# DMA transposes for the second batch's queries, centring moved to DVE, early column sums on GpSimd

## The diff under test

- Query tiles 4 to 7 (the second batch) are transposed by a DMA from SBUF to SBUF, straight into their final place, so that neither TensorE nor DVE handles them. SyncE issues them, among its stores. The rows to be transposed now lie in two of the four landing buffers of the context.
- Tile 0 is loaded, counted, quantised, centred and transposed in two halves of 512 columns.
- DVE centres all eight pieces of the first context (before, GpSimd took pieces 1, 3 and 5). GpSimd adds up pieces 0 to 5, and the column sums become six matmuls where they were 16.
- TensorE starts with 12 matmuls on a matrix of ones, whose results are not used.
- The scalars are loaded by ScalarE's queue; the second normalisation and the correction of x work in halves; the last store goes out in two quarters; the lists of all engines and of the loads are put in another order.

```diff
+        XQ_BY_DMA = (4, 5, 6, 7)
+        CORR_FIRST = (3, 4, 5, 6, 7)
...
-        BY_POOL = (1, 3, 5)
+        BY_POOL = ()
+        SUMMED = 6
...
+        def xq_rows(t):
+            j = t % TB
+            return raw[:, 2 + j // 2, :].bitcast(F16)[:, (j % 2) * D:(j % 2 + 1) * D]
...
+        def wait_xq_t(eng, t):
+            if t in XQ_BY_DMA:
+                eng.wait_ge(xq_t_in[t], 16)
+            else:
+                eng.wait_ge(xq_t_ready, 2 * (t + 1 - sum(i < t for i in XQ_BY_DMA)))
...
+            def load_x_half(h):
+                sl = slice(h * 512, (h + 1) * 512)
+                sp.dma_start(x_sb[:, 0, sl], x[0, 0:P, sl]).then_inc(x_in[0] if h else x0_half, 16)
...
+            def transpose_rows(t):
+                sp.wait_ge(xq_rows_ready, 2 * (t + 1))
+                sp.wait_ge(att_done[t - TB], NH)
+                sp.dma_start_transpose(xq_t[:, t % TB, :, :], xq_rows(t)).then_inc(xq_t_in[t], 16)
...
+            def store_last(q):
+                sp.wait_ge(final_done, NH * (T - 1) + q)
+                sl = slice(q * 256, (q + 1) * 256)
+                sp.dma_start(out[B - 1, (TB - 1) * P:TB * P, sl], x_sb[:, (T - 1) % XS, sl]).then_inc(out_done, 16)
...
             store(0, 0)
             store(0, 1)
+            load_x(7)
+            transpose_rows(4)
             store(1, 0)
-            load_x(7)
             store(1, 1)
             store(2, 0)
+            transpose_rows(5)
+            transpose_rows(6)
             store(2, 1)
             store(3, 0)
             store(3, 1)
+            transpose_rows(7)
...
+            store_last(2)
+            store_last(3)
+            sp.wait_ge(out_done, 16 * (NH * XS + 1))
...
+            def sum_early(c):
+                wait_centred(pool, c)
+                if c >= 2:
+                    pool.wait_ge(early_sums, c - 1)
+                nc.gpsimd.tensor_tensor(ctx_colsum[:, :], ctx_q[:, 0, :] if c == 1 else ctx_colsum[:, :],
+                                        ctx_q[:, c, :], ALU.add).then_inc(early_sums, 1)
...
-            rsqrt(0)
-            rsqrt(1)
-            centre_ctx(1)
-            centre_ctx(3)
-            rsqrt(2)
-            centre_ctx(5)
-            rsqrt(3)
+            ln1_rsqrt(0)
+            ln1_rsqrt(1)
+            ln1_rsqrt(2)
+            sum_early(1)
+            sum_early(2)
+            ln1_rsqrt(3)
+            sum_early(3)
+            sum_early(4)
+            sum_early(5)
...
+            def final_last(q):
+                dve.wait_ge(p2_done, NH * T)
+                sl = x_sb[:, (T - 1) % XS, q * 256:(q + 1) * 256]
+                nc.vector.scalar_tensor_tensor(out=sl, in0=base_acc(T - 1)[1][:, (q - 2) * 256:(q - 1) * 256],
+                                               scalar=th[:, 1:2], in1=sl, op0=ALU.mult,
+                                               op1=ALU.add).then_inc(final_done, 1)
...
+            def warm_up(count):
+                pe.wait_ge(x0_half, 16)
+                for _ in range(count):
+                    nc.tensor.matmul(acc[1][1][:, :].rearrange("p (j r) -> p j r", r=P), ones16[:, :],
+                                     ones16[:, :].unsqueeze(1).to_broadcast([P, 4, P]), start=True, stop=True)
...
             def column_sum_step(k):
-                wait_centred(pe, k)
+                if k >= SUMMED:
+                    wait_centred(pe, k)
+                else:
+                    pe.wait_ge(early_sums, SUMMED - 1)
+                rhs = ctx_q[:, k, :] if k >= SUMMED else ctx_colsum[:, :]
                 for n in range(NH):
-                    mm = nc.tensor.matmul(pair[n][:, :], ones16[:, :], ctx_q[:, k, n * 512:(n + 1) * 512],
-                                          start=(k == 0), stop=(k == K - 1))
-                    if k == K - 1:
+                    mm = nc.tensor.matmul(pair[n][:, :], ones16[:, :], rhs[:, n * 512:(n + 1) * 512],
+                                          start=(k == SUMMED), stop=(k == (K - 1 if not SUMMED else SUMMED - 1)))
+                    if k == (K - 1 if not SUMMED else SUMMED - 1):
                         mm.then_inc(c_ps, 1)
...
+            warm_up(12)
+            transpose_xq(0, 0)
+            transpose_xq(0, 1)
             attend_step(0, 0)
             attend_step(0, 1)
             attend_step(0, 2)
             transpose_xq(1)
-            column_sum_step(2)
-            column_sum_step(3)
+            attend_step(0, 3)
             attend_step(1, 0)
             attend_step(1, 1)
             attend_step(1, 2)
-            attend_step(0, 3)
-            attend_step(0, 4)
-            column_sum_step(4)
+            transpose_xq(2)
             attend_step(1, 3)
             attend_step(1, 4)
+            attend_step(0, 4)
+            attend_step(1, 5)
             attend_step(0, 5)
             attend_step(0, 6)
-            attend_step(1, 5)
+            column_sum_step(6)
             attend_step(0, 7)
-            transpose_xq(2)
+            column_sum_step(7)
             column_sum_step(5)
-            column_sum_step(6)
-            column_sum_step(7)
+            transpose_xq(3)
             attend_step(1, 6)
-            transpose_xq(3)
             attend_half(2, 0, 0)
+            attend_half(3, 0, 0)
+            attend_step(1, 7)
             attend_half(2, 0, 1)
+            attend_half(3, 0, 1)
...
             lora_up(2, 1)
-            transpose_xq(6)
-            base(3, 0, halfk, K)
+            lora_up(3, 0)
             attend_half(4, 0, 0)
+            base(3, 1, 0, halfk)
             attend_half(4, 0, 1)
             attend_half(4, 1, 0)
-            lora_up(3, 0)
             attend_half(4, 1, 1)
-            base(3, 1, 0, halfk)
             base(3, 1, halfk, K)
+            lora_up(3, 1)
             attend_half(5, 0, 0)
-            lora_up(3, 1)
-            attend_half(6, 0, 0)
-            transpose_xq(7)
             attend_half(5, 0, 1)
             attend_half(5, 1, 0)
+            attend_half(6, 0, 0)
+            attend_half(5, 1, 1)
             transpose_xhat(4, 0)
-            attend_half(5, 1, 1)
             attend_half(6, 0, 1)
-            transpose_xhat(4, 1)
             attend_half(6, 1, 0)
-            attend_half(6, 1, 1)
             attend_half(7, 0, 0)
             attend_half(7, 0, 1)
+            transpose_xhat(4, 1)
             attend_half(7, 1, 0)
             attend_half(7, 1, 1)
+            attend_half(6, 1, 1)
...
```

More of the change, by code:

```diff
@@ L149, in gated_block @@
         gsteps = sem("gsteps")
[L150 to L154, removed]
+        x0_half = sem("x0_half")
+        ln1_sums = sem("ln1_sums")
+        ln1_mv = sem("ln1_mv")
+        ln1_var = sem("ln1_var")
+        ln1_rstd = sem("ln1_rstd")
+        ln2_sums = sem("ln2_sums")
+        ln2_mv = sem("ln2_mv")
+        ln2_var = sem("ln2_var")
+        ln2_rstd = sem("ln2_rstd")
         coef_ready = sem("coef_ready")
@@ L159, in gated_block @@
         xq_t_ready = sem("xq_t_ready")
+        xq_t_in = [sem(f"xq_t_in{t}") for t in range(T)]
         ctx_u8_ready = sem("ctx_u8_ready")
@@ L162, in gated_block @@
         ctx_q_pool = sem("ctx_q_pool")
+        early_sums = sem("early_sums")
         colsum_done = sem("colsum_done")
@@ L209, in gated_block, with part @@
         W_PIECES = NH * W_HALF
[L212 to L216, removed]
+        WHOLE = (slice(0, D), 2)
+        def part(h):
+            return WHOLE if h is None else (slice(h * 512, (h + 1) * 512), 1)
+        XQ_BY_DMA = (4, 5, 6, 7)
+        CORR_FIRST = (3, 4, 5, 6, 7)
         def parts_until(t, h):
@@ L240, in piece_raw, with wait_rows_taken @@
             return pieces[i][3]
+        def wait_xq_t(eng, t):
[3 more added lines that the diff above has]
+                eng.wait_ge(xq_t_ready, 2 * (t + 1 - sum(i < t for i in XQ_BY_DMA)))
+        def wait_rows_taken(eng, t):
+            if t in XQ_BY_DMA:
+                eng.wait_ge(xq_t_in[t], 16)
+            else:
+                eng.wait_ge(xq_tr, 2 * (t + 1 - sum(i < t for i in XQ_BY_DMA)))
         pair = (misc, t_ps)
@@ L287, in store @@
                              x_sb[:, t % XS, sl]).then_inc(out_done if t >= T - XS else slot_stored[t], 16)
-            sp.dma_start(par[:, :], scalars.broadcast_to([P, 6])).then_inc(par_in, 16)
-            load_x(0)
+            def store_last(q):
+                sp.wait_ge(final_done, NH * (T - 1) + q)
+                sl = slice(q * 256, (q + 1) * 256)
+                sp.dma_start(out[B - 1, (TB - 1) * P:TB * P, sl], x_sb[:, (T - 1) % XS, sl]).then_inc(out_done, 16)
+            load_x_half(0)
+            load_x_half(1)
             load_x(1)
             load_ctx(0)
+            load_router()
+            load_x(2)
             load_ctx(1)
             load_ctx(2)
-            load_router()
+            load_x(3)
             load_ctx(3)
-            load_x(2)
+            load_ctx(4)
             load_ctx(5)
-            load_ctx(4)
-            load_x(3)
             load_ctx(6)
             load_ctx(7)
-            load_piece(11)
```

(211 more changed lines are left out.)

334 lines of the change are left out of this document (157 added, 177 removed).

## What the kernel has to compute

```python
# x (2, 512, 1024); ctx (2, 1024, 1024); W (1024, 1024); A (8, 16, 1024); B (8, 1024, 16)
q1 = fake_quant(layernorm(x)); q2 = fake_quant(ctx)          # (round(v/s + z) - z) * s, 0..255
x = x + tanh(g_xattn) * (q1 @ q2)
h = layernorm(x)
routing = softmax(h[:, 179:-1].mean(1) @ router_W.T + router_b)
t = einsum('bsd,erd->bser', h, A)
lora = einsum('bser,eor,be->bso', t, B, routing) * 2.0
return x + tanh(g_ffn) * (h @ W.T + b + lora)
```

## Where the time went without the edit

| what | before |
|---|---|
| time, median of 3 | 178.53 us |
| the profiled execution | 178.2 us |
| its span | 176.2 us |
| PE busy | 158.1 us (90%) |
| DVE busy | 112.4 us (64%) |
| ACT busy | 66.7 us (38%) |
| POOL busy | 61.6 us (35%) |
| PE idle, waiting for DVE's centred pieces | 11.0 us, then 0.5 us |

### Its profile

One profiled execution on the slowest core, in us unless ns is written; L12 is line 12 of the kernel. 1 busy time (PEld: TensorE's weight loads), 2 busy tenths in 40 slices (PEclk: granted clock), 3 DMA queues, 4 the chain that ended last, 5 costly groups with the idle time before them and its releaser, 6 DMA issues.

```text
span 176.2 us, 2234 instructions
## 1 busy us (share of the span) xinstructions
PE 158.1 (90%) x790; PEld 114.9 (65%) x790; DVE 112.4 (64%) x209; ACT 66.7 (38%) x87; POOL 61.6 (35%) x51
## 2 busy tenths in 40 slices
PE   0049899879999996999999999999999999999992
PEld 0023354457888875888775855488887788888881
DVE  0868999598699796895088987994953234100311
ACT  3097985777997859932110202022020000000000
POOL 2143457699599499500001024110790000000000
PEclk9999999999999999999999999999999999999999
DMA  3999999994085050171030100000000003200031
GB/s 68 412 366 411 375 392 389 390 405 139 0 276 206 26 212 0 68 233 60 0 119 2 60 29 34 0 0 4 0 0 0 0 0 141 100 0 0 18 149 71
DMA packets 10619, 22.71 MB, mean 129 GB/s; under 512 B 2034, under 2 KB 3058, under 8 KB 10610
## 3 DMA queue, kind: packets, MB, share of 16 engines
q1 hardware_dynamic: 10610, 22.58, 35.1%
HBM read 18.39 MB, written 4.19 MB: 128 GB/s over the span
## 4 chain that ended last, share of the span: by engine, by line
PE 60%; DVE 1%; issue 0%; DVEq 0%; ACT 0%
PE acc L993 15%; PE acc L995 14%; PE acc L994 14%; PE acc L957 8%; PE tr L988 2%; PE t_ps L993 1%; PE tr L924 1%; PE acc L1021 1%; PE t_ps L994 1%; PE t_ps L995 1%; DVE route_row L720 1%; DVE x_sb L742 0%; PE misc L1062 0%; PE misc L1056 0%; PE misc L975 0%; PE t_ps L975 0%
## 5 line engine op out<-in xcount | busy, mean ns | idle before, releaser
L993 PE MATMUL acc<-w_hi,xt_hi 128*128 128x512 f32 x96 | 38.0, 396 | 0.0
L995 PE MATMUL acc<-w_hi,xt_lo 128*128 128x512 f32 x96 | 37.4, 390 | 0.0
L994 PE MATMUL acc<-w_lo,xt_hi 128*128 128x512 f32 x96 | 37.4, 389 | 0.0
L742 DVE SCALAR_TENSOR_TENSOR x_sb<-acc,th,x_sb 128x512 f32<-128x512 f32 x16 | 11.7, 748 | 31.7 <-PE acc L995 31.7
L364 POOL TENSOR_TENSOR rstd<-var_eps,neg_half 128x1 f32<-128x1 f32 x16 | 9.7, 611 | 56.7 <-DVE var_eps L591 32.5
L374 POOL TENSOR_TENSOR w_lo<-w_land,w_hi 128x1024 fp32r<-128x1024 f32 x8 | 22.4, 2816 | 2.9 <-ACT w_hi L461 2.9
L586 DVE BATCH_NORM_STATS2 stats<-x_sb 128x6 f32<-128x512 f32 x32 | 20.5, 681 | 2.0 <-DMA x_sb<-x 2.0
L382 POOL TENSOR_TENSOR x_sb<-x_sb,gbias 128x1024 f32<-128x1024 f32 x8 | 19.9, 2498 | 5.4 <-DVE xhat L682 2.8
L995 PEld LDWEIGHTS acc<-w_hi,xt_lo 128*128 128x128 f32 x96 | 18.0, 188 | 3.8
L993 PEld LDWEIGHTS acc<-w_hi,xt_hi 128*128 128x128 f32 x96 | 18.0, 188 | 3.7
L994 PEld LDWEIGHTS acc<-w_lo,xt_hi 128*128 128x128 f32 x96 | 18.1, 188 | 3.6
(11 more groups left out here) (96 smaller groups left out, 245.7 us busy)
## 6 DMA issues: line engine op xcount, KB each, us to landing
x_sb<-x SPq DMA_DIRECT2D x8, 512.0 KB, 6.7
w_land<-ctx SPq DMA_DIRECT2D x8, 512.0 KB, 7.9
w_land<-w_t SPq DMA_DIRECT2D x8, 512.0 KB, 10.9
raw<-ctx SPq DMA_DIRECT2D x8, 512.0 KB, 5.3
out<-x_sb SPq DMA_DIRECT2D x16, 256.0 KB, 2.1
b_land<-b_t SPq DMA_DIRECT2D x2, 256.0 KB, 10.2
a_land<-a_t SPq DMA_DIRECT2D x2, 256.0 KB, 12.0
gbias<-bias SPq DMA_DIRECT2D x1, 512.0 KB, 13.9
```

Of the source, the lines that this page charges most:

```text
L742: nc.vector.scalar_tensor_tensor(out=sl, in0=base_acc(t)[n][:, :], scalar=th[:, 1:2], in1=sl, op0=ALU.mult, op1=ALU.add).then_inc(final_do ...
L993: nc.tensor.matmul(dst, lhs_hi, rhs_hi, start=first, stop=False)
L994: nc.tensor.matmul(dst, lhs_hi, rhs_lo, start=False, stop=False)
L995: return nc.tensor.matmul(dst, lhs_lo, rhs_hi, start=False, stop=last)
```

## A guess before measuring

TensorE was taken to bound the kernel; 1.8 us (late transposes) + 2.6 us (early work) + 0.4 us (end) = 4.8 us gained, so about 173.7 us from 178.53, range 169.5 to 178.5 us.

## Measured

The edit cost 4.8% of the run time.

The changed kernel took 186.83 us (median of 4 runs, 185.43 to 187.48), the kernel before 178.04 us in the same measurement. The ratio is 1.048 (95% interval 1.039 to 1.057): 8.8 us slower. The profiled execution took 187.4 us with a span of 185.6 us, against 178.2 and 176.2.

A forecast was written before the change was run, and what follows sets the result against it.

The forecast's parts named there:

- the early term: In TensorE's early list: 2.6 us gain counted, under half of 5.6 us saved by column sums, first transpose and warm-up.
- 5.6 early microseconds: Early in TensorE's list: 2.2 us from ten column-sum matmuls, about 1.4 us from an earlier query transpose, some 2 us from warm-up.
- The condition the forecast had set: In TensorE's early list: work removed counts only as far as the context pieces and DVE keep up; no size of its own.
- The first query transpose: At 12.04 us on TensorE: should come about 1.4 us earlier, with tile 0 in halves and no column sum before it.
- the slow spell: TensorE's first matmuls show 0.59 us, start 0.39 apart, later ones need 0.38 and 0.22; warm-up should take this, some 2 us.
- Column sums: First batch on TensorE: ten column-sum matmuls go, at a spacing of 0.22 us, 2.2 us before the early discount.
- Late transposes: Second batch: four tile transposes of 0.45 us each leave TensorE, counting in full for 1.8 us.
- The end: Last DVE pass and store: two quarters should give about 0.4 us of the 0.75 us pass.
- The rival: DMA transposes queued among stores land 2.1 us late each, losing 8.4 us, about 182 us; slower by over 1% had 0.10.
- the 0.10: Whole kernel: the chance given to a result slower by over 1%.

## Looking back

### Why the prediction was wrong

The forecast was 173.7 us (169.5 to 178.5) with 0.78 for faster; the time was 186.83 us, 4.8% slower.

**The main cause.** GpSimd adds up six centred pieces in five passes of 2.1 to 2.6 us. While one of them runs, several kinds of DVE's passes from SBUF to SBUF stand still: a centring (the pass that turns a piece of the context into f16) that takes 0.69 us shows 2.37, a pass on one column 2.07 instead of 0.15, and it ends with the GpSimd pass, within 0.02 us (the centring, which still has its own work to do, 0.54 us after it). That took 8.0 us from DVE in the stage in which TensorE waits for DVE. GpSimd's next passes, the low parts of W, which both kernels have, came behind the additions and held three more DVE passes for 5.9 us, where before the same point of the kernel before they lengthened none; the first transpose of the second stage came 12.5 us late. In the kernel before, with DVE centring all eight pieces, adding these five passes, whose result nobody read, raised the time from 177.74 to 189.92 us, with 13.2 us of held DVE passes and that transpose 12.3 us late. Taking them out of the changed kernel brought it from 186.83 us down to 175.9 and 176.7 in two runs (181.2 and 181.4 in two others). With memsets of similar length in place of the additions, GpSimd was as busy but read nothing, and the time was 186.05 us: wide DVE passes were held all the same.

**The step that failed** is the early term: "Of these 5.6 early microseconds I count under half, 2.6 us, because DVE now centres three more pieces and GpSimd's five additions may hold the column sums." It looked for the price in the wrong places. In the kernel before, the three centrings moved to DVE cost nothing (177.74 us against 177.78), and the column sums were not what TensorE waited for. The condition the forecast had set, that early work counts only as far as the context pieces and DVE keep up, was the right one; it did not see what would slow DVE. The additions' effect on DVE's passes was not in the sum at all. Instead of 2.6 us won, 12.5 us were lost up to the first transpose of the second stage (46.07 us against 33.55).

**Start and warm-up.** The first query transpose was forecast 1.4 us earlier and came 1.8 us earlier (10.21 us instead of 12.04). But it was not the step that set the start of attention, which began at 16.62 us instead of 13.86, and at 14.78 without the additions, since the copy of the transposed half stands behind centring passes in DVE's list. The warm-up was to take the slow spell, worth 2 us. Its twelve matmuls ran from 4.22 to 9.38 us, 0.43 us for each, as slow as the spell they were to take. Behind the transposes of tile 0 (10.21 to 11.32 us) TensorE idled 5.3 us; the granted clock was 0.57 on average between 12 and 16 us, and the first six attention matmuls took 2.74 us (2.31 before). Nothing of the 2 us came. The Trainium skill, "TensorE: Matmul & The Clock Gate", section "What's actually happening", says that the default state is throttled and that activity releases it; the trace agrees: the granted clock was 1.00 while the transposes ran (10.20 to 11.40 us) and 0.50 from 14 to 16 us, inside the idle time.

**Column sums.** Ten matmuls fewer, 2.2 us, were gone from the list as forecast, but TensorE waited 12.2 us for DVE in that stage, so little of it can have counted; no run separated it.

**The other parts of the change.** With the additions gone and GpSimd centring its three pieces again, the remaining parts took 181.02 us against 177.78, 3.2 us more; with the additions gone and all centrings on DVE the faster two of four runs took 176.3 us, 1.5 us less, where the forecast for the whole change was 4.8. In the run with GpSimd centring, TensorE idled 3.7 us there for the first normalised half tile, behind correction passes on DVE (0.74 us each, two of them 3.51 us) that GpSimd passes over the low parts of W held. The same hold was at work, and the forecast's sum had no term for it.

**Late transposes.** That four transposes leave TensorE and that this counts in full was right in kind: forecast 1.8 us, and the stretch from the second stage's first transpose to the end is 3.1 us shorter. The other reorderings are in that figure too and were not separated.

**The end.** The two quarters were to bring 0.4 us. From the start of the last pass (the first quarter) to the end of the span it takes 3.3 us (182.32 to 185.6) where it took 3.2 (173.00 to 176.2). The first quarter took 0.48 us and both 0.88, against 0.75 for the undivided pass. Nothing was won.

**The rival.** The way named as strongest for a slower kernel, DMA transposes that land late and cost 8.4 us, did not happen. They took 3.1 to 3.9 us to land, not 2.1, but in the changed kernel TensorE is busy for 30.00 of 30 us between 80 and 110 us and 29.97 of 30 up to 140. The kernel was slower for another reason than the one that had the 0.10.

### What to carry to other kernels

A pass on GpSimd is priced by what it does to DVE, not by GpSimd's idle time: where DVE sets the pace, a long GpSimd pass can cost it most of its length (here 1.2 to 1.9 us for each of 2.1 to 2.6 us), even in a pass on a single column. Work that follows on GpSimd moves too, and may come to lie beside DVE passes that it did not meet before. Look for DVE passes of one shape with two durations, and lay GpSimd's timeline beside them; if the ends coincide, give that work to an engine with room (here TensorE's ones matmuls). The warm-up of TensorE that ended 7.2 us ahead of the first attention matmul bought nothing here; one that reaches up to it was not tried. Work taken off an engine that is waiting can be expected to buy little.

### What the runs showed of the hardware

- The hold depends on the pair of passes: statistics of x (0.68 us at 16.49 us, inside the addition of 16.31 to 18.44) and, in the kernel before, a copy from PSUM (0.68 us at 28.51 us, inside the low part of W of 27.80 to 30.81) were not lengthened; centrings, with one input of 1024 columns from SBUF to SBUF, were held by additions (2.37 us) and by memsets (1.90 us), while a one-input pass on 128x1 (0.27 us at 29.70, inside the low part of W of 29.61 to 31.94) was not; the two-input pass on 128x1 was held by additions (2.07 us) and not by memsets (0.20 us).
- A GpSimd addition of 128x1024 f16 took 2.12 us at best, the same addition on DVE in the second batch 0.69 us in the kernel before.
- A DMA transpose of 128x1024 f16 from SBUF to SBUF landed 3.1 to 3.9 us after its issue, with no idle time of TensorE beside it.
